# A vision transformer block: softmax and context on 19 full tiles per image in place of 24

**Profile.** How to read it: one execution, slowest core, us unless ns; L and a number is a source line. 1 busy time by engine, 2 the same in 40 slices (tenths; PEclk the granted TensorE clock), 3 DMA queues, 4 the chain that set the end, 5 groups by cost and what they waited for, 6 DMA issues and landing times. The chain is left out here.

```text
span 5237.8 us, 103946 instructions
## 1 busy us (share of the span) xinstructions
PE 2809.6 (54%) x25499; PEld 2164.8 (41%) x25499; DVE 4515.3 (86%) x7957; ACT 3884.5 (74%) x9714; POOL 1363.9 (26%) x2822
## 2 busy tenths in 40 slices
PE   5888864444211111111111788888865006999998
PEld 5777751111000000000000666666643005888888
DVE  5666669999999999999999999999944997888884
ACT  4666655555699999999997899999866774655663
POOL 5555531111000000000000566666500002333330
PEclk9999985555555555555555555555555557999999
DMA  5777668888422222222221444444487773222221
GB/s 194 249 246 246 243 196 195 194 194 194 107 67 65 65 67 65 65 68 66 64 68 48 125 131 129 131 132 129 126 238 225 209 200 97 73 72 72 76 77 48
DMA packets 413047, 688.54 MB, mean 131 GB/s; under 512 B 41184, under 2 KB 264544, under 8 KB 406496
## 3 DMA queue, kind: packets, MB, share of 16 engines
q1 hardware_dynamic: 405936, 610.80, 40.7%
q10 hardware_dynamic: 7056, 77.07, 4.0%
HBM read 377.64 MB, written 310.08 MB: 131 GB/s over the span
## 5 line engine op out<-in xcount | busy, mean ns | idle before, releaser
L902 ACT ACTIVATE ex<-n_out,sc 98x196 f32<-98x196 uint8 x3072 | 1361.1, 444 | 103.3 <-DVE n_out L940 103.2
L627 PE MATMUL ps_s<-qki_in 16*98 16x196 bf16 x3072 | 217.7, 380 | 1264.0 <-DVE n_out L940 1254.3
L940 DVE SCALAR_TENSOR_TENSOR n_out<-ps_s,sc,max 98x1568 uint8<-98x1568 f32 x384 | 710.8, 1851 | 13.7
L1084 PE MATMUL ps_at<-identb,at 98*98 98x98 bf16 x6144 | 602.2, 285 | 175.5 <-DVE at L996 123.0
L928 DVE TENSOR_REDUCE rowmax<-ps_s 98x8 f32<-98x1568 f32 x384 | 683.9, 1781 | 3.4 <-PE ps_s L627 3.4
L1084 PEld LDWEIGHTS ps_at<-identb,at 98*98 98x98 bf16 x6144 | 540.4, 198 | 314.1 <-DVE at L996 264.7
L627 PEld LDWEIGHTS ps_s<-qki_in 16*98 16x98 bf16 x3072 | 94.4, 173 | 1387.2 <-DVE n_out L940 1370.0
L1038 ACT ACTIVATE c_ex<-n_in,sc 98x1568 f32<-98x1568 uint8 x384 | 601.3, 1603 | 33.5 <-DMA n_in<-scratch_n 30.6
L996 DVE TENSOR_SCALAR at<-c_ex,rowsum 98x196 bf16<-98x196 f32 x1920 | 602.0, 376 | 5.2 <-ACT c_ex L1038 5.2
L902 ACT ACTIVATION_READ_ACCUMULATOR ex<-n_out,sc (+1 forms) x3072 | 571.2, 186 | 0.0
L996 POOL TENSOR_SCALAR at<-c_ex,af_now 98x196 bf16<-98x196 f32 x1152 | 484.9, 431 | 0.0
(11 more groups left out here) (248 smaller groups left out, 7777.3 us busy)
## 6 DMA issues: line engine op xcount, KB each, us to landing
xp<-in_x ACTq DMA_DIRECT2D x49, 1536.0 KB, 6.4
scratch_n<-n_out SPq DMA_DIRECT2D x128, 450.2 KB
n_in<-scratch_n SPq DMA_DIRECT2D x128, 450.2 KB
scratch_qk<-qk SPq DMA_DIRECT2D x49, 768.0 KB, 3.7
qkf<-scratch_qk SPq DMA_DIRECT2D x512, 73.5 KB, 3.0
scratch_qki<-qki_out SPq DMA_DIRECT2D x128, 294.0 KB, 2.6
qki_in<-scratch_qki SPq DMA_DIRECT2D x128, 294.0 KB, 2.8
scratch_ctx<-cx SPq DMA_DIRECT2D x128, 294.0 KB, 2.9
```

What stands on the lines that cost most here:

```text
L627: mm = nc.tensor.matmul(ps[:, 2 * j + c, 0:S], qki[32 * j:32 * j + DH, g * S + c * P:g * S + (c + 1) * P], qki[32 * j:32 * j + DH, (G + g) ...
L902: ins = nc.scalar.activation(ex[:, (par + g) % 2, k * S:(k + 1) * S], n[:, par, g, k * S:(k + 1) * S], ACT.Exp, scale=p.col("neg_s_unit", ...
L940: nc.vector.scalar_tensor_tensor(out=n[:, par, g, :].rearrange("p (n s) -> p n s", s=S), in0=ps_s[:, slot, :, 0:S], scalar=p.col("neg_s_f" ...
L1084: mm = nc.tensor.transpose(ps_t[:, slot, j // 2, o:o + P], at[:, g, 2 * j + c, m * P:(m + 1) * P], p.identb[0:P, 0:P])
```

**Timings so far.**

| quantity | before |
| --- | --- |
| median of 3 runs | 5247.5 us (5242.63 to 5250.78) |
| profiled execution, its span | 5239.57 us, 5237.8 us |
| busy: PE, DVE, ACT, POOL | 54%, 86%, 74%, 26% of the span |
| 1250 to 2700 us (softmax): busy PE, DVE, ACT, POOL | 244.45, 1415.78, 1304.47, 21.39 us of 1450; granted clock 0.50 |
| 2730 to 3900 us (context, then part of the next stage): busy PE, DVE, ACT, POOL | 851.51, 1083.03, 1032.48, 552.89 us of 1170; granted clock 0.50 |
| transposes (L1084), 98 columns, 6144 of them | 602.2 us busy |
| maximum of 588 columns (L814, stage of the score peak) | 764 ns each |
| reciprocal of all row sums (L954), 98x3072, once | 19.4 us |

**Reference program.**

```python
def fake_quant(x, bits=BITS):
    qmax = float(2 ** (bits - 1) - 1)
    scale = jnp.maximum(jnp.max(jnp.abs(x)), 1e-08) / qmax
    q = jnp.clip(jnp.round(x / scale), -qmax, qmax) * scale
    return x + jax.lax.stop_gradient(q - x)
...
scores = jnp.einsum('bhqd,bhkd->bhqk', q, k) / jnp.sqrt(jnp.float32(Dh))
scores = fake_quant(scores)
attn = fake_quant(jax.nn.softmax(scores, -1))
ctx = jnp.einsum('bhqk,bhkd->bhqd', attn, v)
ctx = ctx.transpose(0, 2, 1, 3).reshape(B, S, D)
ctx = fake_quant(ctx)
```

**Change tried.** The 12 heads' 196 query rows are 2,352 rows, which now lie in 19 tiles of 128 partitions. A head's first 128 rows are a tile; the next 64 rows of two heads share one; the last four rows of all twelve heads (48 rows) are one tile, for which GpSimd copies the queries into a block-diagonal operand. The three groups of an image have 8, 8 and 3 tiles. VectorE in the softmax stage finds and rounds the maxima of two groups back to back, then counts. In the context stage GpSimd scales 4, 4 and 1 of the tiles; transposes are 128 columns wide, the last tile is turned by a product with a 0/1 matrix, the copies from PSUM are laid out by group, and the context products of an image are made together, one image later. Semaphores are allocated by stage and given back, and SyncE clears those of the stage before at the start of each stage.

```diff
+def clear_ended(p, sp):
+    for s in p.ended_sems:
+        sp.sem_clear(s)
...
+    def next_phase(self):
+        ended = self.phase_sems, self.phase_stack
+        self.phase_sems, self.phase_stack = [], ExitStack()
+        return ended
...
 def phase_softmax(p):
     nc, d, B = p.nc, p.dram, p.B
-    W = 2 * J * S
-    p.rowsum = p.persistent("rowsum", [P, B, 2 * HEADS])
+    T = 19
+    p.rowsum = p.persistent("rowsum", [128, B, T])
     p.af = p.rowsum
...
         qki = sb("qki_in", [128, 2, 2 * G * S], BF16)
-        rowmax = sb("rowmax", [P, 2, 2 * J])
-        max16 = sb("max16", [P, 2, 2 * J], I16)
-        n = sb("n_out", [P, 2, G, W], U8)
-        ex = sb("ex", [P, 2, W])
+        tails = sb("f_tails", [128, 2, G, 32], BF16)
+        zero, idle = sb("f_zero2", [1, 1]), sb("f_idle2", [1, 1])
+        rowmax = sb("rowmax", [128, 2, 2 * J])
+        max16 = sb("max16", [128, 2, 2 * J], I16)
+        n = sb("n_out", [128, 2, T * S], U8)
+        ex = sb("ex", [128, 2, 2 * J * S])
         top, topall = sb("f_top", [128, 1]), sb("f_topall", [128, 1])
-        ps_s = ctx.enter_context(nc.psum_tensor("ps_s2", [P, 2, 2 * J, 256], F32))
+        ps_s = ctx.enter_context(nc.psum_tensor("ps_s2", [128, 2, 4, 512], F32))
...
+                def head(ps, tile, par, h, first, n, at):
+                    g, j = divmod(h, J)
+                    mine = slice(32 * j, 32 * j + DH)
+                    mm = nc.tensor.matmul(ps[at:at + n, tile // 2, (tile % 2) * S:(tile % 2 + 1) * S],
+                                          qki[mine, par, g * S + first:g * S + first + n],
+                                          qki[mine, par, (G + g) * S:(G + g + 1) * S], start=True, stop=True)
+                    return mm
                 def body(b, par, left):
                     pe.wait_ge(qki_loaded[par], landed(b, par))
-                    for g in range(G):
-                        u = 3 * b + g
+                    for k in range(3):
+                        u = 3 * b + k
+                        ps = ps_s[:, (par + k) % 2]
                         pe.wait_ge(n_ready, freed(u))
-                        score_matmuls(nc, pe, ps_s[:, (par + g) % 2], qki[:, par, :], g).then_inc(scores_ready, 1)
+                        if k == 0:
+                            for h in range(8):
+                                mm = head(ps, 2 * (h % J) + h // J, par, h, 0, 128, 0)
+                        elif k == 1:
+                            for h in range(8, 12):
+                                head(ps, 2 * (h - 8), par, h, 0, 128, 0)
+                            for h in range(8):
+                                mm = head(ps, 2 * (h % J) + 1, par, h, 128, 64, 64 * (h // J))
+                        else:
+                            for h in range(8, 12):
+                                head(ps, 2 * (h // 2 - J), par, h, 128, 64, 64 * (h % 2))
+                            pe.wait_ge(tails_ready, done(b))
+                            for i, g in enumerate((0, 1, 2, 0)):
+                                mm = nc.tensor.matmul(ps[32 * i:32 * i + 32, 2, 0:S], tails[:, par, g, :],
+                                                      qki[:, par, (G + g) * S:(G + g + 1) * S], start=True, stop=True)
+                        mm.then_inc(scores_ready, 1)
...
                 def body(b, par, left):
-                    for g in range(G):
-                        u = 3 * b + g
+                    for k in range(3):
+                        u, slot = 3 * b + k, (par + k) % 2
                         act.wait_ge(n_ready, done(u))
                         act.wait_ge(exp_ready, u + 5)
-                        for k in range(2 * J):
-                            col = 2 * J * g + k
-                            ins = nc.scalar.activation(ex[:, (par + g) % 2, k * S:(k + 1) * S], n[:, par, g, k * S:(k + 1) * S], ACT.Exp,
-                                                       scale=p.col("neg_s_unit", 1, P),
+                        for c in range(tiles(k)):
+                            col = 8 * k + c
+                            ins = nc.scalar.activation(ex[:, slot, c * S:(c + 1) * S], n[:, par, col * S:(col + 1) * S], ACT.Exp,
+                                                       scale=p.col("neg_s_unit"),
                                                        accum_out=p.rowsum[:, bass.ds(b, 1), col:col + 1].rearrange(
                                                            "p a n -> p (a n)"))
...
+                nc.gpsimd.memset(zero[:], 0.0).then_inc(tails_clear, 1)
+                nc.gpsimd.memset(tails[:], 0.0).then_inc(tails_clear, 1)
+                give(pool, (tails_ready, 2))
+                pool.wait_ge(tails_clear, 2)
+                def body(b, par, left):
+                    pool.wait_ge(qki_loaded[par], landed(b, par))
+                    if not isinstance(b, int) or b >= 2:
+                        pool.wait_ge(scores_ready, 3 * b - 1)
+                    pool.wait_ge(tails_ready, before(b))
+                    nc.gpsimd.tensor_tensor(idle[:], zero[:], zero[:], ALU.add)
+                    for j in range(J):
+                        ins = nc.gpsimd.tensor_copy(
+                            tails[32 * j:32 * j + DH, par, :, 4 * j:4 * j + 4],
+                            qki[32 * j:32 * j + DH, par, 0:G * S].rearrange("p (g t) -> p g t", g=G)[:, :, 192:S])
+                    ins.then_inc(tails_ready, 1)
+                images(pool, B, body, lead=2)
...
+                def find_max(b, par, k):
+                    u, slot = 3 * b + k, (par + k) % 2
+                    dve.wait_ge(scores_ready, done(u))
+                    dve.wait_ge(max_ready, freed(u))
+                    nc.vector.tensor_reduce(rowmax[:, slot, 0:tiles(k)],
+                                            scored(ps_s[:, slot], k).rearrange("p i (o s) -> p i o s", s=S), AX.X, ALU.max
+                                            ).then_inc(max_found, 1)
+                def round_max(b, par, k):
+                    u, slot = 3 * b + k, (par + k) % 2
+                    dve.wait_ge(max_found, done(u))
+                    dve.wait_ge(n_ready, freed(u))
+                    nc.vector.tensor_scalar(max16[:, slot, 0:tiles(k)], rowmax[:, slot, 0:tiles(k)], p.col("s_f"), None,
+                                            ALU.mult).then_inc(max_ready, 1)
+                def count(b, par, k):
+                    u, slot, w = 3 * b + k, (par + k) % 2, tiles(k)
+                    if k == 0:
+                        dve.wait_ge(n_stored[par], landed(b, par))
                     dve.wait_ge(exp_ready, u + 1)
...
                     dve.wait_ge(max_ready, done(u))
+                    o, i = (2, 4) if k < 2 else (1, 3)
                     nc.vector.scalar_tensor_tensor(
-                        out=n[:, par, g, :].rearrange("p (n s) -> p n s", s=S), in0=ps_s[:, slot, :, 0:S],
-                        scalar=p.col("neg_s_f", 1, P),
-                        in1=max16[:, slot, :].rearrange("p (n s) -> p n s", s=1).broadcast_to([P, 2 * J, S]),
+                        out=n[:, par, 8 * k * S:(8 * k + w) * S].rearrange("p (i o s) -> p i o s", o=o, s=S),
+                        in0=scored(ps_s[:, slot], k).rearrange("p i (o s) -> p i o s", s=S), scalar=p.col("neg_s_f"),
+                        in1=max16[:, slot, 0:w].rearrange("p (i o s) -> p i o s", o=o, s=1).broadcast_to([128, i, o, S]),
                         op0=ALU.mult, op1=ALU.add).then_inc(n_ready, 1)
+                def find_two(one, two):
+                    find_max(*one)
+                    find_max(*two)
+                    round_max(*one)
+                    round_max(*two)
+                find_two((0, 0, 0), (0, 0, 1))
                 def body(b, par, left):
-                    for g in range(G):
-                        find_max(b, par, g)
-                        round_max(b, par, g)
-                        count(b, par, g)
+                    count(b, par, 0)
+                    if par == 0:
+                        count(b, par, 1)
+                        find_two((b, 0, 2), (b + 1, 1, 0))
+                        count(b, par, 2)
+                    else:
+                        find_two((b, 1, 1), (b, 1, 2))
+                        count(b, par, 1)
+                        count(b, par, 2)
+                        if left:
+                            find_two((b + 1, 0, 0), (b + 1, 0, 1))
                 images(dve, B, body)
...
+    T = 19
+    FIRST, TILES = (0, 8, 16), (8, 8, 3)
+    POOLED = (4, 4, 1)
     SHIFT = 128.0
-    POOLED = 3
     with ExitStack() as ctx:
         def sb(name, shape, dt=F32):
             return ctx.enter_context(nc.sbuf_tensor(name, shape, dt))
-        n = sb("n_in", [P, 2, G, W], U8)
+        n = sb("n_in", [128, 2, T * S], U8)
         vi = sb("vi_in", [P, 2, 2 * HEADS * 32], BF16)
...
+        ex = sb("c_ex", [128, T * S])
+        af_now = sb("af_now", [128, 2, T])
+        zero, idle = sb("c_zero", [1, 1]), sb("c_idle", [1, 3])
```

(212 more changed lines are left out.)

85 lines of the change are left out of this document (32 added, 53 removed).

**After the run.** Slower: a run takes 0.53% more time than it did.

| quantity | before | changed |
| --- | --- | --- |
| median of 5 runs each | 5250.78 us | 5276.52 us (5275.5 to 5281.43) |
| ratio to before | | 1.0053, 95% interval 1.0039 to 1.0068 |
| span of the profiled execution | 5237.8 us | 5274.7 us |
| softmax stage, first maximum to the reciprocal | 1482.2 us (1372.3 to 2854.5) | 1170.3 us (1373.2 to 2543.5) |
| context stage, first scaling of a tile to the last | 897.0 us (2886.7 to 3783.7) | 1240.2 us (2571.3 to 3811.5) |

The kernel became 0.5% slower, where a gain of 7% was forecast. The softmax stage gained 312 us and the context stage lost 343 us. The span grew by 37 us, so the stretches between and around the two stages lost some 6 us more.

The account below looks back on a forecast made before the run. VectorE was taken to bound the softmax stage, with VectorE, ScalarE and TensorE nearly full in the context stage: 5,247 - 325 - 4 - 64 + 10, about 4,864 us. Predicted 4,865 us, range 4,805 to 4,930.

Parts of the forecast that it names:

- 9.0 us an image: Softmax stage: VectorE's time per image falls from 11.55 us to 9.0 us, saving 2.55 x 128 = 325 us.
- 4 us on the reciprocal of the row sums: Reciprocal after the softmax maxima: some 4 us saved.
- the forecast's own terms: Softmax, VectorE: wide maximum and count about 1.75 us each, narrow 0.72 and 0.78; pairs leave about 0.5 us of 0.8 rounding.
- the period at 6.4 us: Context stage: an image falls from 6.89 us to 6.4 us, saving 0.5 x 128 = 64 us.
- the turn and the eviction now wait on each other across four engines: Context stage: transposes and their copies from PSUM wait on each other; stated beside the 6.4 us period, no size given.
- The sums of work: Context stage, per image: VectorE scaling 1.5 us less, evicting 0.7 more; ScalarE about 1.4 less; TensorE about 6 us.
- The way to slower that I named: Context stage without overlap: 9.8 us an image, 370 us added, about 5,300 us; chance of slower 0.02.
- nothing in the rows points there: Claim that the earlier kernel's profile rows give no sign of a context stage without overlap; chance of slower 0.02.
- slows VectorE beside it: Context stage: GpSimd's nine tiles in a shorter period slow VectorE; no size given.
- Semaphores and first loads: Start of each stage: clearing semaphores and first loads behind it add perhaps 10 us.

**Why the prediction was wrong.**

The main cause of the measured outcome is a closed loop of waits that the change makes in the context stage: ScalarE waits for TensorE, TensorE for GpSimd (with VectorE beside it), and GpSimd for ScalarE. It sets 9.69 us an image, and the stage went from 897 to 1,240 us, 343 us more, which ate the 312 us that the softmax stage gained. Moving two of ScalarE's exponentials back ahead of its eviction (its copy of transposed tiles from PSUM) and letting the load of the counts go ahead of the context store, with the whole rest of the change kept, made the time 0.9591 of before and the context stage 996 us. So 244 of the 343 us go with the order of two streams; the other 99 us stay open.

- **Softmax, right in the sum.** Forecast were 9.0 us an image, 325 us in all, and 4 us on the reciprocal of the row sums. An image took 9.14 us, the stage gained 312, and the reciprocal went from 19.4 to 15.4 us. For the same columns, 98 and 128 partitions took the same time (444 and 443 ns for an exponential, 1851 and 1846 for a count). The closeness is in part luck. With the maxima taken one by one instead of in pairs the stage took 1,251 us, so the fewer columns are worth 231 us and the pairs 81, where the forecast's own terms give 288 and 38.
- **Context, wrong.** The forecast took the work of the fullest engine and put the period at 6.4 us; it was 9.69. The step that failed is that it saw "the turn and the eviction now wait on each other across four engines" and added nothing for it. The sums of work were fair: VectorE's was 797 / 128 = 6.2 us, TensorE's 721 / 128 = 5.6. But a sum of busy time is the period only while every engine has work ready. The diff showed the order on ScalarE: the third exponential, the eviction, then the next image's two. The eviction waits for TensorE's turn (its transposes) of the second group. Followed once around, eviction, exponential, copy, exponential (4.6 us), GpSimd's four tiles (2.6 with the start), turn (1.9) and the handovers between (0.6) make the 9.7 us. The loop itself could be read from the diff; only its terms had to be measured.
- **The way to slower that I named** was a context stage as a chain of turn, eviction and product without overlap, at 9.8 us an image, about 5,300 us. The number is nearly what happened; the mechanism is so only in part, since the product is no link of the loop and the exponentials and GpSimd's tiles are. I gave it two chances in a hundred because "nothing in the rows points there". The rows of a kernel before cannot point at an order that only the diff has.
- **What the wait list suggests and what it is.** TensorE spent 550 us of the changed context stage waiting, by the profile, for GpSimd. Giving GpSimd a tile less in each wide group returned 25 us, while moving one exponential ahead of the eviction returned 219 us of the stage. GpSimd was a link of the loop, not its cause.
- **A second loop lay behind the first.** With both exponentials ahead of the eviction the time was 0.9963 of before, less of a gain than with one (0.9629). The context products are made later than before and the context copy stands behind the eviction. SyncE's in-order stream had the load of the counts behind the context store, and ScalarE waited 4.5 us an image for it. The load moved ahead alone changed nothing (1.0060 against 1.0053), the order on ScalarE alone gave 43 us of the stage, both 244.
- **The rest stays open.** With both loops open an image takes 7.8 us, against a forecast 6.4. Part of it the forecast named and gave no term: GpSimd "slows VectorE beside it". In that run a tile takes VectorE 457 ns and GpSimd 557 by the mean, against 376 and 431 in the kernel before, with single ones of up to 2,278 and 1,620 ns. VectorE's work is 7.0 us an image there, so by VectorE alone 6.4 was out of reach in that run. A further wait shows too: GpSimd waits 2.4 us an image for VectorE's copy of its scale factors, which stands late in VectorE's stream. How the 99 us divide between the two was not tested.
- **Semaphores and first loads** were put at 10 us; 37 + 312 - 343 leaves 6 us of span for them and all the rest.

**What to carry to other kernels.**

When a change reorders the stream of one engine or delays a result by one turn of the loop, follow each wait once around the engines and add up the ring, beside the busy time of each engine; the period is at least the longer of the two (here 9.7 us against 6.2). A wait list that names three engines in a circle with nearly equal times points to such a ring, and the engine that it names need not be the one to relieve: here a tile less on GpSimd gave 25 us and another order on ScalarE 219. Look at the stream that issues the DMA transfers too: it is in order, and here a load behind a late store cost 201 us of the stage once the first ring was open. When one ring is opened, look for the next.

**What the runs showed of the hardware.**

VectorE and GpSimd, both reading 32-bit tiles from SBUF for the same operation, slow each other, and not evenly: one instruction is held long while the other engine's run at their usual time. In the changed kernel with both exponentials first and the early load, VectorE's four tiles ran at their usual 314 ns while one of GpSimd's took 1,617 ns in place of 418; 3 us later GpSimd's ran at 419 by the median and one of VectorE's took 1,615 in place of about 310. In the kernel before the longest were 628 ns on GpSimd and 655 on VectorE. That the one causes the other is read from their overlap; no run took one engine's tiles away altogether. The Trainium skill, "GPSIMD Engine Reference", section "Specifications", says that GpSimd shares its SBUF interfaces with VectorE and contends with some of its instructions, those in a mode with two ports or with two SBUF inputs. By that, the trace agrees that there is contention; whether VectorE's scaling runs in such a mode no run here shows.
